# The last tile of every block by single-row transfers from two queues, and ReLU moved from ScalarE to VectorE, in a graph-network layer

**Profiler page.** How to read it: one execution, slowest core, us unless ns; L and a number is a source line. 1 busy time by engine, 2 the same in 40 slices (tenths; PEclk the granted TensorE clock), 3 DMA queues, 4 the chain that set the end, 5 groups by cost and what they waited for, 6 DMA issues and landing times. The chain is left out here.

```text
span 5439.0 us, 55911 instructions
## 1 busy us (share of the span) xinstructions
PE 2033.7 (37%) x10672; PEld 1801.7 (33%) x10672; DVE 1447.2 (27%) x1594; ACT 537.6 (10%) x630; POOL 2879.7 (53%) x3047
## 2 busy tenths in 40 slices
PE   3235454343342343333333334334334333343455
PEld 2134344232242232322322323223223223233344
DVE  3323232222222222222222222222222222222333
ACT  2211010000000000000000000000000000011111
POOL 5544514555555555555555555555555555555465
PEclk6667676666666666666666666666666666666666
DMA  4311111222222222222122122222221222232222
GB/s 123 95 45 50 54 44 55 59 62 58 60 61 57 58 62 58 62 59 62 55 59 63 56 58 63 57 59 61 58 62 56 58 62 58 67 85 81 79 76 63
DMA packets 174198, 342.86 MB, mean 63 GB/s; under 512 B 83543, under 2 KB 95623, under 8 KB 173515
## 3 DMA queue, kind: packets, MB, share of 16 engines
q0 software_dynamic: 97248, 199.36, 13.9%
q1 hardware_dynamic: 57877, 125.02, 7.2%
q10 hardware_dynamic: 18774, 15.81, 1.0%
HBM read 327.11 MB, written 12.81 MB: 62 GB/s over the span
## 5 line engine op out<-in xcount | busy, mean ns | idle before, releaser
L463 POOL DMA_INDIRECT rows<-table,index x1474 | 1397.9, 948 | 1416.0 <-PE seg L592 519.6
L546 PE MATMUL pre<-w_attr_sb,attrs 128*128 128x256 f32 x3126 | 1040.4, 486 | 2872.3 <-DMA attrs<-in_attr 2374.5
L463 POOL DMA_INDIRECT x_all<-table,index x1493 | 1412.5, 946 | 1098.8 <-issue 466.6
L546 PEld LDWEIGHTS pre<-w_attr_sb,attrs 128*128 128x128 f32 x3126 | 726.5, 245 | 3021.6 <-issue 2788.0
L1043 DVE TENSOR_TENSOR x_all<-pre,x_all 128x1024 f32<-128x1024 f32 x192 | 234.6, 1224 | 1649.3 <-DMA x_all<-table,index 832.8
L1043 DVE TENSOR_TENSOR rows<-pre,rows 128x1024 f32<-128x1024 f32 (+1 forms) x190 | 231.5, 1221 | 1623.7 <-DMA rows<-table,index 843.4
L592 PEld LDWEIGHTS seg<-space,rows 128*128 128x128 f32 x3178 | 442.1, 214 | 79.3 <-issue 59.6
L592 PE MATMUL seg<-space,rows 128*128 128x80 f32 x3178 | 429.6, 292 | 64.3 <-issue 60.2
L799 ACT ACTIVATE rows<-rows 128x1024 f32<-128x1024 f32 x199 | 210.0, 1055 | 2366.2 <-issue 1345.3
L1097 DVE TENSOR_REDUCE h_space<-space 128x240 f32<-128x1920 f32 x130 | 438.7, 3375 | 0.0
L592 PEld LDWEIGHTS seg<-space,x_all 128*128 128x128 f32 x3072 | 421.9, 211 | 34.6 <-issue 18.6
(11 more groups left out here) (82 smaller groups left out, 651.9 us busy)
## 6 DMA issues: line engine op xcount, KB each, us to landing
attrs<-in_attr SPq DMA_DIRECT2D x130, 768.0 KB
x_all<-table SPq DMA_DIRECT2D x3008, 0.5 KB
rows<-table SPq DMA_DIRECT2D x2816, 0.5 KB
rows<-table ACTq DMA_DIRECT2D x2688, 0.5 KB
x_all<-table ACTq DMA_DIRECT2D x2496, 0.5 KB
x_all<-table,index POOLq DMA_INDIRECT x1493
rows<-table,index POOLq DMA_INDIRECT x1474
table<-rows SPq DMA_DIRECT2D x25, 224.0 KB
```

The costliest lines, as they stand in the source:

```text
L463: pool.indirect_dma_start(slot_rows(j)[:, t, :], None, source, bass.IndirectOffsetOnAxis(index[0:EDGES, j, t:t + 1], 0))\
L546: return pe.matmul(columns(j, q, PAIR)[:, two * 2 * D:(two + 1) * 2 * D], attrs[:, j % 2, start:start + EDGES], w_attr_sb[:, :], start=Tru ...
```

**Timings so far.**

| | before |
|---|---|
| time, median of 3 | 5445.17 us (5443.03 to 5457.98) |
| profiled execution: time / span | 5440.87 us / 5439.0 us |
| TensorE matmul busy | 2033.7 us, 37% |
| VectorE busy | 1447.2 us, 27% |
| ScalarE busy | 537.6 us, 10% |
| GpSimd busy | 2879.7 us, 53%, 3047 instructions |
| granted TensorE clock, mean | 0.658 of full speed |
| row transfers issued by SP / by ScalarE | 5824 / 5184 |
| indirect gathers issued by GpSimd | 3039 |
| HBM traffic | 62 GB/s over the span |

**Task.**

```python
h = jnp.maximum(_layernorm(x, axis=-1), 0.0)
m_in = jnp.concatenate([h[src], edge_attr], axis=1)
hid = jax.nn.relu(m_in @ msg_w1 + msg_b1)
messages = hid @ msg_w2 + msg_b2
aggregated = jax.ops.segment_sum(messages, dst, num_segments=12500)
u = jax.nn.relu(jnp.concatenate([h, aggregated], axis=1) @ upd_w1 + upd_b1)
out = x + u @ upd_w2 + upd_b2
```

**Change tried.** All eight blocks of a round now have their last tile fetched row by row, half by SP and half by ScalarE (four of eight, by SP alone, near the end). ReLU of the edge rows, from block 3 on, leaves ScalarE: VectorE applies it with `tensor_scalar` (maximum with 0) straight after its sum, and TensorE waits for a new semaphore, `hidden_relued`. ScalarE's loop is left with row transfers only, which no longer wait for the sums of their block.

```diff
@@ -19,8 +19,8 @@
 TILES_B = PAIRS * PAIR
 SLOTS = 8
 AHEAD = 5
-SINGLE = (5, 6, 7, 1, 2, 3)
-SINGLE_LATE = (5, 7, 2)
+SINGLE = (5, 6, 7, 0, 1, 2, 3, 4)
+SINGLE_LATE = (5, 7, 1, 3)
 BATCH = 16
 PARTS = 128 // BATCH
 ROW_BYTES = 4 * 128
@@ -232,7 +232,7 @@
         wide_added = sem("wide_added")
         wide_copied = sem("wide_copied")
         wide_summed = sem("wide_summed")
-        wide_relued = sem("wide_relued")
+        hidden_relued = sem("hidden_relued")
         x_again = [sem(f"x_again{n}") for n in range(2)]
         x_biased = sem("x_biased")
         updates_in = sem("updates_in")
@@ -325,8 +325,7 @@
 
 
             late = isinstance(i, int) and i >= ROUNDS
-            if late and half == 1:
-                return
+            assert not late or half == 0
             each = PARTS if late else PARTS // 2
             tiles = SINGLE_LATE if late else SINGLE
             total = len(tiles) * each
@@ -577,13 +576,20 @@
                                         identity[0:EDGES, 0:EDGES])
                 last.then_inc(early_turned, 1)
 
+            def wait_relu(b, s):
+
+                if isinstance(b, int) and b < EARLY:
+                    pe.wait_ge(relued, s + 1)
+                else:
+                    pe.wait_ge(hidden_relued, s + (1 - EARLY * PAIRS))
+
             def hidden_sums(i, j, q):
                 b = block_of(i, j)
                 s = b * PAIRS + q
 
                 if q == 0:
                     pe.wait_ge(masks_made, b + 1)
-                pe.wait_ge(relued, s + 1)
+                wait_relu(b, s)
                 if q == 0:
 
                     need(pe, part_copied, b - 1)
@@ -614,10 +620,7 @@
                 tiles = tiles_of(b, q)
                 with pe.Fori(0, WINDOWS) as w:
 
-                    if isinstance(b, int) and b > FINAL:
-                        pe.wait_ge(wide_relued, s - FINAL * PAIRS - (PAIRS - 1))
-                    else:
-                        pe.wait_ge(relued, s + 1)
+                    wait_relu(b, s)
                     pe.wait_ge(wide_masks, s * WINDOWS + w + 1)
                     for t in range(tiles):
                         last = pe.matmul(seg[:, 0, 0:WIDE], slot_rows(j)[:, q * PAIR + t, :], mask_wide[:, t, :],
@@ -821,19 +824,14 @@
                 if s + 2 < EARLY * PAIRS:
                     early_normalise(s + 2)
 
-            def relu_block(i, j):
-                for q in range(pairs_of(block_of(i, j))):
-                    relu_hidden(i, j, q)
-                    fetch_rows(act, 1, i, j, q, PAIRS)
-
             act.wait_ge(offsets_made, 1)
             for k in range(UNROLL):
                 act.wait_ge(table_stored[k], 16 * len(CUT) * GBODIES)
             for j in range(EARLY, SLOTS):
-                relu_block(0, j)
+                fetch_rows(act, 1, 0, j, 0, 1)
             with act.Fori(1, ROUNDS) as i:
                 for j in range(SLOTS):
-                    relu_block(i, j)
+                    fetch_rows(act, 1, i, j, 0, 1)
 
             def load_x(g):
                 for p, q in CUT:
@@ -860,16 +858,8 @@
 
             load_x(0)
             load_x(1)
-            for i in range(ROUNDS, -(-(LAST + 1) // SLOTS)):
-                for j in rounds_of(i):
-                    b = block_of(i, j)
-                    for q in range(pairs_of(b)):
-                        relu_hidden(i, j, q)
-                        fetch_rows(act, 1, i, j, q, PAIRS)
-                        if q == (1 if b == LAST - 1 else PAIRS - 1):
-                            for g, at in FINISH.items():
-                                if at == b:
-                                    finish_group(g)
+            for g in FINISH:
+                finish_group(g)
             for g in REST:
                 finish_group(g)
             store_out(GROUPS - 1)
@@ -1155,11 +1145,11 @@
 
                     dve.wait_ge(wide_added, m + 1)
 
-            def relu_wide(i, j, q):
+            def relu_rows(i, j, q):
                 b = block_of(i, j)
                 hidden = slot_rows(j)[:, q * PAIR:q * PAIR + tiles_of(b, q), :].rearrange("p t d -> p (t d)")
                 dve.wait_ge(summed, b * PAIRS + q + 1)
-                dve.tensor_scalar(hidden, hidden, 0.0, None, ALU.max).then_inc(wide_relued, 1)
+                dve.tensor_scalar(hidden, hidden, 0.0, None, ALU.max).then_inc(hidden_relued, 1)
 
             def finish_group(g):
                 dve.sem_inc(updates_in, 1)
@@ -1192,11 +1182,11 @@
                     if early and s + 2 < EARLY * PAIRS:
                         early_statistics(s + 2)
                     sum_rows(i, j, q)
+                    if not early:
+                        relu_rows(i, j, q)
                     if early and s + 2 < EARLY * PAIRS:
                         early_scales_of(s + 2)
                     if wide:
-                        if isinstance(b, int) and b > FINAL:
-                            relu_wide(i, j, q)
                         accumulate_wide(i, j, q)
                         continue
                     if q == 1:
@@ -1231,6 +1221,7 @@
                 for q in range(PAIRS):
                     if q < PAIRS - 1:
                         sum_rows(*one, q)
+                        relu_rows(*one, q)
                     if q == 0:
                         sum_masks(*behind(*one, 1))
                         copy_sums(*behind(*one, 1))
@@ -1240,8 +1231,10 @@
                 make_masks(*two)
                 sum_masks(*one)
                 sum_rows(*one, PAIRS - 1)
+                relu_rows(*one, PAIRS - 1)
                 for q in range(PAIRS_LAST):
                     sum_rows(*two, q)
+                    relu_rows(*two, q)
                 accumulate(*behind(*one, 1))
                 copy_sums(*one)
                 sum_masks(*two)
```

**Outcome.** The kernel now needs 12.3% more time.

| | before | after |
|---|---|---|
| time, median of 10 each | 5444.1 us (5425.35 to 5476.03) | 6113.96 us (6102.36 to 6142.88) |
| profiled execution's span | 5439.0 us | 6139.4 us |
| VectorE / ScalarE busy | 1447.2 / 537.6 us | 1722.0 / 134.1 us |
| TensorE matmul busy | 2033.7 us | 2035.2 us |
| row transfers issued by SP / by ScalarE | 5824 / 5184 | 7872 / 6976 |

The kernel is slower: the ratio is 1.1233, with a 95% interval of 1.1204 to 1.1262. That is 670 us between the medians. The changed kernel does the same arithmetic on TensorE in the same busy time.

The account below looks back on a forecast made before the run. SyncE's (SP's) instruction stream was taken as the bound; 2048 added rows at 0.385 us, 790 us, plus 36 us for some at a higher price, on the kernel before's 5444.1 us gave 6270 us, range 5950 to 6650.

Parts of the forecast that it names:

- SP's stream of single-row transfers: Between start and tail, SP's unpaused issuing bounds each block; 64 rows a block instead of 48, slower with chance 0.92.
- This step: In each block, SP's rows delay the attribute load; TensorE waited 2176.6 us, and GpSimd, three chunks ahead at most, is held.
- The price of a row: On SP, 2048 added rows fall mostly at 0.385 us each, 790 us, against 1454 us at 0.71 us.
- ReLU's move: From ScalarE to an idle VectorE: changes a chunk's delay by well under a microsecond.
- the low price: SP's cost per row with GpSimd idle: 0.385 us, 790 us for 2048 rows.
- the higher price: SP's cost per row beside GpSimd's gathers, 0.71 to 0.82 us; some added rows were expected above 0.385 us.
- The last stage: The tail, outside the stretch said to be bound by SP; its added rows were still counted among the 2048.
- ScalarE's queue: In each block, ScalarE, freed of ReLU, issues its 64 rows without waiting for sums and should keep up.
- The saved gathers: 30 GpSimd gathers at 1.25 us, 38 us, off the path; rival with SP slack: about 5407 us, faster 0.05.

**Why the prediction was right, and which terms were mis-sized.**

**The main cause: SP's stream of single-row transfers bounds each block, and it got a third more rows.** With the row fetches alone put into the kernel before, it took 6194.53 us against 5464.49 us (ratio 1.1329), which is the whole loss and somewhat more. With a quarter of SP's rows left out of the changed kernel, so that SP again issued 48 a block, the ratio fell from 1.1233 to 1.0243; with a quarter left out of both queues, to 0.9818; with a quarter left out of ScalarE's alone it stayed at 1.119. Leaving them out on SP alone and on ScalarE alone takes the same number of rows from the loop, so it isn't the number of transfers that counts but which queue issues them.

**How a busy share of 53% on the busiest engine hid the bound.** The prediction read it from SP's timeline, which the table of busy times doesn't hold: rows, index load, attribute load, rows, in the rows that it read with never more than some 2 us between them. The attribute load stands behind the rows in program order, so TensorE sees the long row fetch as a late attribute load, and GpSimd, held three chunks ahead of TensorE, sees it as a wait for TensorE. This step held: after the change the chain of waits puts 55% of the span on SP's queue, and between attribute loads 24 and 104 the profile lists no wait of SP for any other engine, neither before nor after. The Trainium skill, Perfetto Trace Analysis, section What "DMA-bound" means, lists this case, an issuing engine whose sequencer track is solid with DMA slices; the trace agrees, with 64 rows in 43.67 us and the next load 3.0 us later.

**The price of a row.** The prediction took 0.385 us a row, read where GpSimd stood idle, as the price for most of the 2048 added rows, and not the 0.71 to 0.82 us read beside GpSimd's gathers. In the main this held, but not as exactly as it looks. Between blocks 16 and 112, 1536 more rows took 587.9 us more, 0.383 us each; that this meets 0.385 is chance, because ReLU's move is in it. The same stretches in four kernels, the kernel before, with ReLU alone moved, with the rows alone added, and with both (us, by the start of VectorE's masks):

| blocks | before | ReLU moved | rows added | both |
|---|---|---|---|---|
| 3 to 16 | 391.6 | 394.1 | 482.8 | 480.5 |
| 16 to 112 | 3869.2 | 3819.2 | 4506.8 | 4457.1 |
| 112 to 129 | 662.3 | 661.1 | 700.0 | 701.3 |

In the loop the rows cost 638 us whether ReLU had moved or not, 0.415 us each, which is some 46 us over the low price; the 36 us that the prediction had added for rows at the higher price were needed. Multiplying the average price by the added rows would have given over 1500 us.

The argument was that a slower SP leaves GpSimd idle for longer, so that the added rows fall into idle time. The traces agree: GpSimd's busy share went from 54% to 47% of the loop, and the mean cost of a row from 0.75 to 0.67 us. Read another way, what the gathers add goes with the gathers and not with the rows: the rows of a block took 36.2 us before and 43.2 us after, of which 48 and 64 rows at the price beside an idle GpSimd are 18.5 and 25.0 us; the rest, 17.7 and 18.2 us, hardly changed, and neither did the gathers in a block, 23.2 and 23.0.

Why a row costs more beside gathers isn't settled by these runs. It isn't the issuing of transfers alone that slows: SP's moves between registers, one ahead of each transfer, took 29 ns each while GpSimd was idle and up to 1.4 us in the loop (changed kernel, 780 to 895 us and 1304 to 5023 us: count, then shortest, median and longest in ns):

```profile
L349 SPq MOVE rows<-table x256: 29/29/29, 786.5 to 894.8; - x128
L349 SPq MOVE rows<-table x2560: 2/29/1409, 1445.6 to 4970.8; - x197
```

**What made 6270 us too high (6113.96 us measured).** The forecast has 825 us more than the kernel before; the medians differ by 670 us, and the spans of the profiled executions by 700. Two terms were mis-sized; of the 125 us between 825 and 700 they make some 110, and the rest is mainly a start (to block 3) that got 17 us shorter.
- The last stage. Of the 2048 rows, 256 lie behind block 112. The prediction kept SP's bound to the time between the start and the tail, and yet charged these rows like the others, some 99 us; that stretch grew by 39.0 us (37.7 us with the rows alone added). SP isn't the bound there all the time: in the kernel before it waited 165 us in that stretch until VectorE had used up earlier attributes, and in the changed kernel 36 us. So part of the added rows went into time in which SP had waited. SP's longest waits between blocks 112 and 129 (total us, times, longest), first in the kernel before and then in the changed one:

```profile
SPq L426 <- DVE x_all L1043: 124.8, 6, 34.3
SPq L424 <- DVE rows L1043: 34.3, 1, 34.3
```

```profile
SPq L423 <- DVE rows L1033: 34.3, 1, 34.3
```

- ReLU's move was put at nothing, as off the path. With ReLU moved alone, and ScalarE's row fetches no longer waiting for sums, the kernel took 5383.49 us against 5464.49 us (0.9839, interval 0.9781 to 0.9897), a gain of 1.6%. By the table above the gain lies in the loop, 50 us there with the added rows and without. Which of the two made it, ReLU's shorter instruction (0.69 us on VectorE against 1.06 us on ScalarE) or the fetches that run freely, isn't told apart.

**ScalarE's queue.** The prediction expected ScalarE, freed of ReLU, to keep up with its own 64 rows a block. It did, but only because SP was slower. With SP put back to 48 rows, ScalarE's 64 rows became the bound: VectorE waited 1731 us for singly fetched rows between 1000 and 4700 us, and ScalarE's backlog held the output reloads back by 108.2 us. The Trainium skill, Perfetto Trace Analysis, section DMA Optimizations, advises to balance transfers over the engines that can issue them when issue is the bound. The runs agree with a limit: in the loop before the change SP's rows alone filled 36.2 of a block's 40.3 us, and ScalarE's 64 rows take 40.5 us even where it runs freely, so neither queue could take another 16 rows for free.

**The saved gathers.** GpSimd's 30 gathers, at 1.25 us, were put off the path. The runs agree: the changed kernel with both queues put back to 48 rows, which has the 30 gathers fewer, and the kernel with ReLU alone moved, which has them all, are not told apart (0.9818 and 0.9839 of the kernel before), and GpSimd waited longer for TensorE after the change, as the page shows (busy us, mean ns, idle time before and what ended most of it).

```profile
L462 POOL DMA_INDIRECT rows<-table,index x1458 | 1384.6, 950 | 1782.6 <-PE seg L598 880.1
```

For the same kind of gather the page of before has 519.6 us of waits for TensorE.

**What to carry to other kernels.**

An engine that only issues transfers has no busy share: read its timeline, and if one issue follows the other without a pause, count its instructions as the bound before giving it more. Price added work at what it costs in the time it will fall into, here the time in which the slower issuer lets the other engine idle, rather than at the average. When two queues share work, run each with its old share, and then both: taking the load off one showed the other as the next bound at 1.0243, and only both together brought the time back to 0.9818. And when two edits go together, measure each alone before the total is read as the price of one: here 0.383 us a row was 0.415 us less what the other edit gave back.

**What the runs showed of the hardware.**

A single-row transfer of 512 bytes from SP, with its share of the address loads, cost 0.39 us with GpSimd idle (64 rows in 24.97 us) and 0.75 us on average in a loop in which GpSimd ran gathers for 54% of the time. Register moves on SP were slowed in such a loop too, from 29 ns to 1.4 us at most. ScalarE's rows didn't slow SP's: with 48 rows on ScalarE instead of 64, SP's 64 rows took 43.3 us instead of 43.2 us in a block. The Trainium skill, Perfetto Trace Analysis, section DMA Instruction — HWDGE (DVE, Sync), describes one descriptor generator that two issuing sequencers lock in turn; at this rate of issue no cost of that could be seen between SP and ScalarE. VectorE's `tensor_scalar` on 128x1024 floats took 0.695 us, where ScalarE's activation on the same tile took 1.06 us.
